# Decoder layer on one core: output projection as three products of parts, weights split as they land, and all engines in a new order

## The chip, the core and the metric

The kernel runs on one NeuronCore of a Trainium2 chip. The metric is device time in microseconds (us) of one execution, over several executions. An engine is called PE (TensorE, matrix products), ACT (ScalarE), DVE (VectorE), POOL (GpSimd) or SP (SyncE, which issues all the DMAs here).

## The reference, cut to what matters

Three sublayers, each with a residual and a layer norm without scale or offset: self-attention with a threshold, cross-attention over a context of 375 keys with 16 heads of 16, and a mixture of 8 linear experts, two for each token. 32 batches of 112 tokens, 256 channels, all float32.

```python
# x (32,112,256), ctx (32,375,256), mask (32,1,112,375)
probs = softmax(x @ x.T / 16); vac = sum of probs < 0.01; sparse = probs >= 0.01, renormalised
x = layernorm(x + sparse @ x + 0.01 * vac * column_sums(W))
q, k, v = x @ Wq + bq, ctx @ Wk + bk, ctx @ Wv + bv           # 16 heads of 16
attn = softmax(where(mask, -1e15, q @ k.T / 4)) @ v
x = layernorm(x + attn @ Wo + bo)
p = softmax(x @ Wr); two largest p_e of eight
x = layernorm(x + sum_e p_e * (x @ Wi[e] @ Wo[e]))
```

## The kernel before, in words

The whole layer is one program with the order of every engine written out by hand. Each engine runs `for it in range(FIRST, LAST + 1)` over a list of steps; `at(it + 2, K0)` means "the step K0 of batch it + 2", so one pass of the list holds steps of six batches in different stages. Batches are 112 tokens; the expert stage works on tiles of 128 tokens instead (28 tiles), so with `at_tile` one iteration in eight has no tile (`SPAN` is 8): the three interior ones are called short iterations below, the others full.

Steps of one batch, in the order of the data:

- **Self-attention.** `Sc` (PE, L1234), softmax and threshold on DVE and ACT, `PT`, `sparseT`, `att`, `x_cas`, `y1`, layer norm (`stats1`, `mom1` on DVE, `var1`, `rstd1` on POOL, `normalize_x1`), then `x1T`.
- **Projections.** Products that need float32 precision and run on 32-bit reduced operands (`f32r`) are made of three: a matrix is split into a high part (rounded) and a low part (the rest), and high by high, high by low and low by high are added. Keys `K0`, `K1` (L1280, L1292) and values `V0` to `V2` (L1303 to L1325) are such, with the context split by ACT (`high_context`, L673) and POOL (`low_context`, L527) and the weights split once by DVE (`split_weights`, L784). Queries `qT` (L1269) and the output projection `Wo` (L1363) are plain float32 matmuls.
- **Stacking.** ACT and DVE split keys and queries (`k_hi`, `k_lo`, `q_hi`, `q_lo`) and SP copies them into `k_stack` and `q_stack` so that one matmul of 96 rows does the three products of parts (`stack_keys`, L377, 3 DMAs for each of 4 pairs; `stack_queries`, L364, through DRAM). There is one `k_hi`, `k_lo`, so `k_hi0` of the next batch (L606) waits for all twelve copies. Row 97 of the stack holds the negated row maximum, which `neg_max_to_stack` (L386) brings.
- **Scores twice.** `scores` (L1183), 16 a batch, with `head` on DVE (L821) adding the mask and taking the maximum; `mx0`, `mx1` (L1336, L1342) transpose the maxima, `nmaxT0`, `nmaxT1` on ACT negate them. `score_block` (L1200), 12 a batch, makes the scores again transposed in one of two banks, on top of the mask that `lay_mask` (ACT, L552) has put there; `exponent` (ACT, L566) takes exp, `weigh_values` (L1218) multiplies by the values in two octets of 24 small matmuls.
- **Output.** `o_sb`, `oT`, `rden`, `o_norm`, `aT` (L1353), `attnT` (ACT, L683), `Wo`, `y2` (DVE, L970), layer norm, `x2T`, its split.
- **Experts.** `lg` and the gates, then `m0` to `m3` (L1396, six matmuls of 512 columns each) and eight `expert` steps on DVE (L1035).

Before the first batch `expert_product` (L1370) multiplies the two weight matrices of each expert (E0 to E7), ACT and DVE split the product (`high_expert`, L701, `low_expert`, L812). PE takes these at fixed places of the list: E0 to E4 ahead of the first scores, E5 to E7 later. `free` (L1169) makes a use of a PSUM bank wait until the last use was read, by the table `USES` (three banks G0 to G2).

The start of SP's list:

```python
L407                sp.wait_ge(weights_in, 16 * WEIGHTS)
L408                settle(sp)
L409                for e in range(EARLY):
L410                    expert_weights(e)
...
L424            rows(wq_sb, wq)
L425            columns(bq_col, bq)
L426            rows(wk_sb, wk)
L427            rows(wv_sb, wv)
```

## Time and profile before

| | |
|---|---|
| median of 3 runs | 766.76 us (766.58 to 767.17) |
| the profiled execution's own time | 766.06 us |
| its span, first to last instruction | 764.3 us |
| PE busy | 728.9 us, 95% |
| DVE busy | 644.8 us, 84% |
| ACT busy | 584.9 us, 77% |
| POOL busy | 195.9 us, 26% |
| mean granted clock of PE | 0.987 |
| DMA queues' share of 16 engines | 53.8% |

The page gives busy time by engine, 40 slices of the span, the chain of waits that ended last, and groups of instructions by line. Matmuls are pipelined: a matmul's own duration is longer than the distance to the next one. Where a matmul's price in a stream is wanted, the chain of waits gives it, since it follows from end to end.

### The profile page before, as it was taken

To read this page: it belongs to the slowest core of one execution; us is meant where nothing else is said; L and a number is where in the kernel's file an instruction comes from. 1 tells how busy PE (TensorE), PEld (TensorE's weight loads), DVE (VectorE), ACT (ScalarE), POOL (GpSimd) and SP (SyncE) were. 2 spreads that over 40 slices of the span, in tenths; PEclk is the share of its full clock that TensorE was granted. 3 is DMA by queue.
4 is the path that set the end of the run, shared out by engine and by line. 5 is a ranking of instruction groups with operands and counts; after the bars stand their busy time and mean duration, and the time that the engine had idled before them with its cause. 6 is when DMAs were issued, how large, how long until landed. Compare 5 with 4: busy or idle time off the path is not lost.

```text
span 764.3 us, 21722 instructions
## 1 busy us (share of the span) xinstructions
PE 728.9 (95%) x7176; PEld 648.4 (85%) x7176; DVE 644.8 (84%) x2562; ACT 584.9 (77%) x1447; POOL 195.9 (26%) x288
## 2 busy tenths in 40 slices
PE   4879999999999999999999999999999999999986
PEld 3767888899899888898998888989988989898764
DVE  2667788999999988899999988999999988998866
ACT  1448897787888797878887798888887888888750
POOL 4223221233232131332321232323212332231001
PEclk8989999999999999999999999999999999999998
DMA  8657665556554566555455665655456566544200
GB/s 245 182 151 201 171 165 128 160 148 163 136 156 135 136 167 166 143 157 142 139 154 130 166 173 152 161 130 160 132 133 162 153 169 168 133 109 114 66 21 27
DMA packets 75663, 110.87 MB, mean 145 GB/s; under 512 B 14224, under 2 KB 59168, under 8 KB 75552
## 3 DMA queue, kind: packets, MB, share of 16 engines
q1 hardware_dynamic: 75552, 109.49, 53.8%
q8 instruction: 58, 0.95, 0.6%
q14 instruction: 53, 0.43, 0.2%
HBM read 50.23 MB, written 18.35 MB: 90 GB/s over the span
## 4 chain that ended last, share of the span: by engine, by line
PE 84%; SPq 5%; DMA 4%; ACT 3%; issue 2%; DVE 2%; POOLq 0%; POOL 0%; DVEq 0%; ACTq 0%
PE psum L1405 21%; PE psum L1197 11%; PE psum L1228 10%; PE psum L1212 10%; PE psum L1299 4%; PE psum L1288 4%; PE psum L1366 3%; PE psum L1275 3%; PE psum L1332 3%; DMA k_stack<-k_hi 3%; PE psum L1321 3%; PE psum L1310 3%; SPq L383 2%; PE psum L1350 2%; PE psum L1250 1%
## 5 line engine op out<-in xcount | busy, mean ns | idle before, releaser
L830 DVE CUSTOM_DVE_ANT_0 scores_left<-psum,mask_add 112x375 f32<-112x375 f32 x512 | 267.0, 542 | 38.9 <-PE psum L1197 35.2
L576 ACT ACTIVATE probsT<-psum 125x448 f32<-125x448 f32 x384 | 200.6, 538 | 19.5 <-PE psum L1212 18.9
L561 ACT ACTIVATE psum<-mask_u 125x448 f32<-125x448 uint8 x384 | 204.3, 544 | 2.2
L1197 PE MATMUL psum<-k_stack,q_stack 96*112 96x376 f32 x512 | 190.1, 374 | 5.6 <-issue 3.6
L1212 PE MATMUL psum<-q_stack,k_stack 97*125 97x224 f32 x768 | 153.8, 281 | 3.0 <-ACT psum L561 2.6
L1212 PEld LDWEIGHTS psum<-q_stack,k_stack 97*125 97x125 f32 x768 | 132.5, 188 | 14.3 <-ACT psum L561 4.7
L529 POOL TENSOR_TENSOR ctx_lo<-ctx_sb,ctx_hi 128x752 fp32r<-128x752 f32 x32 | 57.9, 1810 | 328.8 <-ACT ctx_hi L675 328.8
L1046 DVE SCALAR_TENSOR_TENSOR late<-psum,gate,late 128x256 f32<-128x256 f32 x224 | 107.9, 482 | 31.0 <-PE psum L1405 19.7
L1197 PEld LDWEIGHTS psum<-k_stack,q_stack 96*112 96x112 f32 x512 | 91.8, 180 | 18.6 <-issue 11.2
L1405 PE MATMUL psum<-we_hi,x_hi 128*128 128x512 f32 x224 | 90.0, 402 | 0.6 <-DVE gate_nmax L992 0.6
L1405 PE MATMUL psum<-we_lo,x_hi 128*128 128x512 f32 x224 | 89.0, 397 | 0.0
L1405 PE MATMUL psum<-we_hi,x_lo 128*128 128x512 f32 x224 | 89.0, 397 | 0.0
L1228 PE MATMUL psum<-probsT,v_sb 125*17 125x112 f32 x3072 | 86.0, 260 | 1.3 <-ACT probsT L576 1.3
L1228 PEld LDWEIGHTS psum<-probsT,v_sb 125*17 125x17 f32 x3072 | 69.8, 97 | 10.3 <-ACT probsT L576 1.6
L496 POOL TENSOR_SCALAR var_eps<-moments 112x1 f32<-112x1 f32 x32 | 7.0, 218 | 189.0 <-DVE moments L906 189.0
L1405 PEld LDWEIGHTS psum<-we_hi,x_lo 128*128 128x128 f32 x224 | 42.6, 190 | 10.1
L1405 PEld LDWEIGHTS psum<-we_hi,x_hi 128*128 128x128 f32 x224 | 42.8, 191 | 5.7 <-DVE gate_nmax L992 0.7
L1405 PEld LDWEIGHTS psum<-we_lo,x_hi 128*128 128x128 f32 x224 | 42.7, 191 | 5.5
L616 ACT ACTIVATE k_hi<-psum,bk_col 128x375 fp32r<-128x375 f32 x32 | 18.4, 575 | 36.2 <-PE psum L1288 24.9
L830 DVE DVE_READ_ACCUMULATOR2_ANT nmax<- 112x1 f32 x512 | 42.2, 82 | 0.0
L524 POOL TENSOR_SCALAR mask_add<-mask_u 112x375 f32<-112x375 uint8 x32 | 37.9, 1186 | 2.6
L1275 PE MATMUL psum<-x1T,wq_sb 128*128 128x112 f32 x256 | 34.4, 278 | 0.0
(159 smaller groups left out, 1558.2 us busy)
## 6 DMA issues: line engine op xcount, KB each, us to landing
k_stack<-k_hi SPq DMA_DIRECT2D x256, 94.0 KB, 2.2
q_stack<-q_scratch SPq DMA_DIRECT2D x96, 224.0 KB, 3.6
ctx_sb<-in_context_T SPq DMA_DIRECT2D x32, 376.0 KB, 3.0
k_stack<-k_lo SPq DMA_DIRECT2D x128, 94.0 KB, 2.3
q_scratch<-q_lo SPq DMA_DIRECT2D x32, 224.0 KB, 2.2
q_scratch<-q_hi SPq DMA_DIRECT2D x32, 224.0 KB, 2.5
xT<-in_x_T SPq DMA_DIRECT2D x32, 112.0 KB, 2.8
x_sb<-in_x SPq DMA_DIRECT2D x32, 112.0 KB, 3.2
```

Of the source, the lines that this page charges most:

```text
L524: nc.gpsimd.tensor_scalar(mask_add[b % 2][:, :], mask_u8[b % MASKS][0:TOK, 0:KEYS], BIG, None, ALU.mult)\
L529: nc.gpsimd.tensor_tensor(ctx_lo[b % 2][:, :, :], ctx_sb[b % 2][:, :, :], ctx_hi[b % 2][:, :, :].bitcast(fp32), ALU.subtract)\
L561: nc.scalar.activation(psum[0:KP, ST_BANKS[i % 2], 0:4 * TOK].rearrange("p (h q) -> p h q", h=4), mask_u8[b % MASKS][:, KEYS + t * TOK:KEY ...
L576: nc.scalar.activation(probsT[:, place, i % KT, :], psum[0:KP, ST_BANKS[i % 2], 0:4 * TOK], ACT.Exp, scale=-1.0).then_inc(probs_ready, 1)
L830: nc.vector.tensor_tensor_reduce(scores_left[:, n % 2, :], psum[0:TOK, S_BANKS[n % 2], 0:KEYS], mask_add[b % 2][:, :], 1.0, 3.0e38, ALU.ad ...
L1046: nc.vector.scalar_tensor_tensor(out=mix[:, :], in0=bank_of[f"m{e // 2}"][0:ROWS, (e % 2) * DIM:(e % 2 + 1) * DIM], scalar=gates[t % 2][:, ...
L1197: nc.tensor.matmul(psum[0:TOK, S_BANKS[n % 2], 0:KEYS_EVEN], q_stack[s][0:96, pair, odd, c, :], k_stack[s][0:96, pair, c, :], start=True, ...
L1212: mm = nc.tensor.matmul(psum[0:KP, ST_BANKS[i % 2], 2 * e * TOK:2 * (e + 1) * TOK].rearrange("p (h q) -> p h q", h=2), k_stack[s][:, pair, ...
L1228: mm = nc.tensor.matmul(o_bank[32 * j:32 * j + HEAD_DIM + 1, group * TOK:(group + 1) * TOK], v_sb[b % STACKS][0:KP, t, 4 * group + j, :], ...
L1275: mm = nc.tensor.matmul(bank_of["qT"][:, r * TOK:(r + 1) * TOK], wq_sb[:, c, r * 128:(r + 1) * 128], x1T[:, c, :], start=(c == 0), stop=(c ...
L1288: mm = nc.tensor.matmul(bank_of["K0"][:, 0:KEYS_EVEN], w_part[:, c, 0 * 128:1 * 128], x_part[:, c, :], start=(n == 0), stop=(n == 3 * DC - 1))
L1405: mm = nc.tensor.matmul(bank_of[name][0:ROWS, 0:width], x_part[:, c, :], w_part[:, c, :], start=(n == 0), stop=(n == len(parts) - 1))
```

## The change

Four things, by name:

1. **`Wo` in three products of parts.** `wo_hi`, `wo_lo` are made once on DVE (`split_output`), `attnT` writes the high part `attn_hi`, a new DVE step `attn_rest` the low part `attn_lo`, and `Wo` is six `f32r` matmuls in place of two float32 ones.
2. **Weights split as each lands.** The loads of `wk` and `wv` have semaphores of their own and are issued earlier; `split_weights` becomes `split_keys` and `split_values`, with places far earlier in DVE's list. `wv_sb` lies in `scores_left`.
3. **Expert loads among the stack copies.** The loads of E0 to E7 stand in SP's loop. In their issue order E0 to E4 stay together, E5 and E7 keep their waits, E6 moves behind batch 0's copies.
4. **New orders of all engines**, with the table `USES`, a few waits dropped or moved to match, one iteration fewer in the labels, and for the last batch the mask laid by DVE (`lay_last`) in place of ACT.

```diff
-PRODUCT_PLACE = (0, 1, 2, 3, 4, 5, 6, 7)
+PRODUCT_PLACE = (0, 1, 2, 4, 3, 5, 6, 7)
...
-FIRST, LAST = -5, BATCH + 4
+FIRST, LAST = -5, BATCH + 3
...
             def load_context(b):
-                if b >= 2:
-                    sp.wait_ge(done["ctx_lo"], b - 1)
-                settle(sp)
...
             load_x(0)
             sp.dma_start(const_sb[:, :], consts).then_inc(consts_in, 16)
+            load_context(0)
+            rows(wk_sb, wk, wk_in)
             sp.dma_start(attn_wT[:, :, :], attn_w_T.rearrange("(c p) n -> p c n", p=128))\
               .then_inc(attn_w_in, 16)
-            load_context(0)
+            rows(wv_sb, wv, wv_in)
             rows(wq_sb, wq)
             columns(bq_col, bq)
-            rows(wk_sb, wk)
-            rows(wv_sb, wv)
...
             def attnT(b):
                 act.wait_ge(done["aT"], b + 1)
-                nc.scalar.activation(attn_T[:, :], bank_of["aT"][:, 0:DC * TOK], ACT.Copy).then_inc(done["attnT"], 1)
+                nc.scalar.activation(attn_hi[:, :], bank_of["aT"][:, 0:DC * TOK], ACT.Copy).then_inc(done["attnT"], 1)
...
+            def split_keys():
+
+                dve.wait_ge(wk_in, 16)
+                nc.vector.tensor_copy(wk_hi[:, :, :], wk_sb[:, :, :]).then_inc(split_done, 1)
+                dve.wait_ge(split_done, 1)
+                nc.vector.tensor_tensor(wk_lo[:, :, :], wk_sb[:, :, :], wk_hi[:, :, :].bitcast(fp32), ALU.subtract)\
+                  .then_inc(split_done, 1)
...
+            def split_output():
+
+                nc.vector.tensor_copy(wo_hi[:, :, :], wo_sb[:, :, :]).then_inc(split_done, 1)
+                dve.wait_ge(split_done, 6)
+                nc.vector.tensor_tensor(wo_lo[:, :, :], wo_sb[:, :, :], wo_hi[:, :, :].bitcast(fp32), ALU.subtract)\
+                  .then_inc(split_done, 1)
...
+            def attn_rest(b):
+                dve.wait_ge(done["attnT"], b + 1)
+                nc.vector.tensor_tensor(attn_lo[:, :], bank_of["aT"][:, 0:DC * TOK], attn_hi[:, :].bitcast(fp32),
+                                        ALU.subtract).then_inc(done["attn_lo"], 1)
+
+            def lay_last(b, i):
+
+                if i == 0:
+                    dve.wait_ge(mask_in[b % MASKS], turn(b, 1, MASKS))
+                dve.wait_ge(probs_ready, BLOCKS * b + i - 1)
+                t = i % KT
+                nc.vector.tensor_scalar(
+                    psum[0:KP, ST_BANKS[i % 2], 0:4 * TOK].rearrange("p (h q) -> p h q", h=4),
+                    mask_u8[b % MASKS][:, KEYS + t * TOK:KEYS + (t + 1) * TOK].unsqueeze(1).broadcast_to([KP, 4, TOK]),
+                    BIG, None, ALU.mult).then_inc(last_laid, 1)
...
             def Wo(b):
+                if b == 0:
+                    pe.wait_ge(split_done, 7)
                 free("Wo", b)
-                for c in range(DC):
-                    mm = nc.tensor.matmul(bank_of["Wo"][0:TOK, 0:DIM], attn_T[:, c * TOK:(c + 1) * TOK],
-                                          wo_sb[:, c, :], start=(c == 0), stop=(c == DC - 1))
+                for n, (c, attn, w_part) in enumerate(
+                        (c, *parts) for parts in ((attn_hi, wo_hi), (attn_hi, wo_lo), (attn_lo, wo_hi)) for c in range(DC)):
+                    mm = nc.tensor.matmul(bank_of["Wo"][0:TOK, 0:DIM], attn[:, c * TOK:(c + 1) * TOK],
+                                          w_part[:, c, :], start=(n == 0), stop=(n == 3 * DC - 1))
                 mm.then_inc(done["Wo"], 1)
```

Three places of the new orders. **PE, from the queries of batch 0 to the first scores.** The names: `x1T,wq_sb` is `qT`, `probsT` with 128x256 is an expert product (its weights lie in `probsT`), `xT` is `Sc`. Before:

```order
L1275 MATMUL psum<-x1T,wq_sb 128x112 [waits ax1T_done,weights_in]
L1377 MATMUL psum<-probsT 128x256 [waits k_lo0_done,expert_in3]
L1245 MATMUL psum<-const_sb,sparse 112x112 [waits q1_done,sparse_done]
L1377 MATMUL psum<-probsT 128x256 [waits k_lo1_done,expert_in4]
L1250 MATMUL psum<-x_sb,sparseT 112x256 [waits we_lo_done,sparseT_done]
L1310 MATMUL psum<-wv_hi,ctx_hi 125x256 [waits sparseT_done,setup_dve]
```

and now:

```order
L1339 MATMUL psum<-x1T,wq_sb 128x112 [waits ax1T_done,weights_in]
L1310 MATMUL psum<-const_sb,sparse 112x112 [waits q1_done,sparse_done]
L1444 MATMUL psum<-probsT 128x256 [waits k_lo0_done,expert_in2]
L1303 MATMUL psum<-xT0 112x112 [waits k_lo1_done,x_in0]
L1314 MATMUL psum<-x_sb1,sparseT 112x256 [waits sparseT_done]
L1385 MATMUL psum<-wv_hi,ctx_hi0 125x256 [waits self_exp_done,split_done]
L1374 MATMUL psum<-wv_hi,ctx_hi0 125x256 [waits y1_done,split_done]
L1444 MATMUL psum<-probsT 128x256 [waits v1_done,expert_in4]
L1444 MATMUL psum<-probsT 128x256 [waits v0_done,expert_in3]
```

The product of E2 moved from ahead of `K0` to behind `qT`, and those of E3 and E4 from between `qT` and the values to behind the values; all five still stand ahead of the first scores.

**ACT, the same stretch.** `we_hi` is `high_expert`, `q_sb` are `q0` and `q1`. Before:

```order
L599 ACTIVATE q_sb<-psum,bq_col 128x112 [waits qT_done,weights_in]
L703 ACTIVATE we_hi<-psum 128x2x256 [waits products_done]
L623 ACTIVATE q_sb<-psum,bq_col 128x112 [waits q0_done,weights_in]
L628 ACTIVATE q_hi<-q_sb,const_sb 128x224 [waits q1_done]
L603 ACTIVATE q_hi<-q_sb,const_sb 128x224
```

and now:

```order
L618 ACTIVATE q_sb<-psum,bq_col 128x112 [waits qT_done,weights_in]
L642 ACTIVATE q_sb<-psum,bq_col 128x112 [waits q0_done,weights_in]
L623 ACTIVATE q_hi<-q_sb,const_sb 128x224 [waits q1_done]
L646 ACTIVATE q_hi<-q_sb,const_sb 128x224
L689 ACTIVATE sparseT<-psum 112x112 [waits PT_done]
```

No expert product stands between the two halves of the queries any more.

**PE in the steady state, behind the first octet of values.** `const_sb,nmax` is `mx0`, `wv_hi,ctx_hi` at L1332 and L1396 is the first matmul of `V2`, `wr_parts` is `lg`. Before:

```order
L1197 MATMUL psum<-k_stack,q_stack 112x376 [waits max_ready]
L1332 MATMUL psum<-wv_hi,ctx_hi 125x256 [waits mixed]
...
L1389 MATMUL psum<-wr_parts,x_hi 128x16 [waits x2_lo_done]
...
L1339 MATMUL psum<-const_sb,nmax 8x112 [waits sparseT_done,max_ready]
```

and now:

```order
L1259 MATMUL psum<-k_stack,q_stack 112x376 [waits max_ready]
L1456 MATMUL psum<-wr_parts,x_hi 128x16 [waits x2_lo_done]
...
L1403 MATMUL psum<-const_sb,nmax 8x112 [waits sparseT_done,max_ready]
...
L1396 MATMUL psum<-wv_hi,ctx_hi 125x256 [waits mixed]
```

The values' third part `V2` moved from ahead of `mx0` to behind it.

## Rows read from the trace of the kernel before

**Rows 1.** The page, chain that ended last, shares of the span by engine

```profile
PE 84%; SPq 5%; DMA 4%; ACT 3%; issue 2%; DVE 2%; POOLq 0%; POOL 0%; DVEq 0%; ACTq 0%
```

**Rows 2.** Windows: stretch, us, busy us (count) of PE PEld DVE ACT POOL, clock, DMA

```profile
66.09:85.28 19.19, 18.96 (x209) 16.72 (x213) 14.74 (x58) 17.89 (x45) 5.27 (x7) 1.00 0.72 188
85.28:105.28 20.00, 18.93 (x210) 16.79 (x213) 15.53 (x63) 17.68 (x45) 5.28 (x7) 1.00 0.59 158
127.62:149.94 22.32, 22.32 (x229) 20.19 (x233) 20.41 (x83) 18.15 (x45) 5.93 (x9) 1.00 0.53 142
261.54:280.25 18.71, 17.46 (x201) 15.18 (x205) 16.08 (x66) 16.61 (x42) 5.92 (x9) 1.00 0.66 173
717.16:735.17 18.01, 16.64 (x182) 14.04 (x186) 13.88 (x54) 14.23 (x32) 1.56 (x4) 1.00 0.07 21
```

**Rows 3.** Chain of waits, one full iteration late in the run: start, us, what

```profile
701.52 0.72 PE psum L1310 x6
...
705.81 1.40 PE psum L1405 x6
...
707.58 0.22 PE psum L1212 x2
707.80 0.17 PE psum L1197
...
709.59 0.87 PE psum L1366 x4
```

**Rows 4.** Chain of waits, first short iteration

```profile
265.19 0.17 ACT nmaxT L581
...
272.45 3.59 DMA k_stack<-k_hi
...
276.15 0.57 ACT k_hi L616
...
280.25 1.27 PE psum L1228 x48
```

**Rows 5.** PE in time, start of the program: start, us, engine, line, operation, [idle before <-releaser]

```profile
19.47 0.95 PE L1238 MATMUL psum<-xT 128*112 128x112 f32 x4
22.29 1.89 PE L1377 MATMUL psum<-probsT 128*128 128x256 f32 x8
42.87 0.94 PE L1197 MATMUL psum<-k_stack,q_stack 96*112 96x376 f32 x2 [3.56 <-issue]
```

**Rows 6.** ACT and DVE in time, queries of batch 0

```profile
29.07 0.35 ACT L599 ACTIVATE q_sb<-psum,bq_col 128x112 f32<-128x112 f32 x1 [0.37 <-PE psum L1275]
31.25 0.35 ACT L623 ACTIVATE q_sb<-psum,bq_col 128x112 f32<-128x112 f32 x1
33.13 0.45 DVE L936 SCALAR_TENSOR_TENSOR q_lo<-q_sb,const_sb,q_hi 128x224 fp32r<-128x224 f32 x1
```

**Rows 7.** Chain of waits, batches 0 to 2

```profile
43.80 1.88 PE psum L1299 x6
...
81.61 1.03 PE psum L1299 x6
...
88.25 1.73 PE psum L1377 x8
90.11 0.26 ACT nmaxT L581
...
96.78 4.29 DMA k_stack<-k_hi
```

**Rows 8.** DVE in time: an instruction like attn_rest, and a write of 448 columns to PSUM

```profile
1.24 0.43 DVE L776 MEMSET psum<- 128x448 f32 x1
...
303.84 0.38 DVE L979 TENSOR_TENSOR x_lo<-psum,x_hi 128x224 fp32r<-128x224 f32 x1
```

**Rows 9.** Chain of waits, last batch

```profile
731.70 0.55 ACT probsT L576
...
732.28 0.56 ACT psum L561
```

More of the change, by code:

```diff
@@ L296, in at, with at_last, before_last @@
                 step(b, *which)
+        def at_last(b, step, *which):
+            if b == BATCH - 1:
+                step(b, *which)
+        def before_last(b, step, *which):
+            if live(b) and b < BATCH - 1:
+                step(b, *which)
         def at_tile(b, step, *which):
@@ L602, in q_hi0 @@
             def q_hi0(b):
[L603 to L604 removed]
+                act.wait_ge(done["q1"], b + 1)
+                nc.scalar.activation(q_hi[:, 0, :, :], q_sb[:, :, :], ACT.Copy, scale=head_masks[:, 0:1])
             def k_hi0(b):
@@ L864, in sparse_den @@
             def sparse_den(b):
+                dve.wait_ge(done["sparse"], b + 1)
                 nc.vector.tensor_scalar(sparse_denom[:, :], sparse_sum[:, :], 1e-9, None, ALU.add)\
```

481 lines of the change are left out of this document (255 added, 226 removed), and 19 rows, old and new, of tables (STEPS, USES).

## The prediction

> **What bounds the kernel now.** I read the page's chain of waits first, then windows cut from one start of a batch's first octet of value products to the next, and then the chain inside those windows. The chain is 84% PE, with SP's queue 5% and DMAs 4% [rows 1]: the reader is to see that PE's own work is the bound nearly everywhere, and that the rest is one kind of wait. The windows show where it sits. In a full iteration PE is busy 22.32 of 22.32 us, DVE 20.41, ACT 18.15 [rows 2]; the following iterations have the same length. A short iteration, which has no expert products, lasts 18.71 us with PE busy 17.46; the other two short ones lasted 18.4 and 18.6, worked out the same way. The intervals between batches 0 and 1 and between 1 and 2 last 19.19 and 20.00 us. So there are three regimes: 25 or so full iterations where only less PE work helps, three short ones and the first two that follow another chain, and a start and a tail.
>
> The other chain [rows 4] goes so: `nmaxT0` of the next batch releases SP, SP then issues twelve DMAs at some 0.6 us each, the last copy of keys lands 3.59 us after its issue, and only then `k_hi` of the batch after may be written, at 276.15; 4.1 us later the next octet starts. From 265.36 to 276.15 are 10.8 us in which the length does not depend on PE.
>
> **The output projection.** Today a batch's `Wo` takes 0.87 us of the chain; six split products of the same moving width (256 columns, weights of 125 columns where the new ones have 112) take 0.72 us as a value product [rows 3]. I take 0.72, so 0.15 us a batch. It counts where PE is the bound: 25 full iterations and the last two batches, 27 x 0.15 = **-4.1 us**. Like and like, so the bounds are narrow: -4.8 with all 32, -3 if entering and leaving it costs a little. Two float32 matmuls are four records here, against six. The Trainium skill (FP8 and Floating Point Precision, TensorE Precision Notes) says that true FP32 takes 4 passes through the array. By that rule eight passes become six, `Wo` would take 0.87 x 6/8 = 0.65 us, and the term would be -5.9 us. The value products are the nearer row, so the term stays.
>
> New on DVE is `attn_rest`, by the like instruction 0.38 us [rows 8], once a batch. DVE has 22.32 - 20.41 = 1.9 us free in a full iteration [rows 2], so I cost it nothing; its cover is that slack, and if it is gone the iteration grows by up to 0.38 us. It also lies on the path from `aT` to `Wo`. In a full iteration two blocks, one score and `m1` (0.22 + 0.22 + 0.17 + 1.40 = 2.0 us) stand between them, as before, against `attnT`, about as long as the 0.35 of `q0` [rows 6], the `expert` step ahead of `attn_rest`, no more than 0.5, and 0.38: about 1.3 us. In a short iteration `m1` is missing and `Wo` may wait 0.5 us, off the path, since SP's chain ends later. The split of `wo` on DVE is two instructions, some 1.1 us, once, in a start where DVE is mostly idle.
>
> **The short iterations.** Two moves act on that chain [rows 4]. `V2` (0.72 us) now stands behind `mx0`, and on ACT `nmaxT0` ahead of two exponents and `v2`. Today `nmaxT0` ends 3.8 us after the octet's start (261.54 to 265.36); the new order needs the octet (1.27 and a wait of about 0.2 on leaving it), one score, `mx0` and what ACT has ahead: about 2.3 us, -1.5. Behind `nmaxT0` SP issues the same twelve DMAs. Against it, the octet now stands behind block 9 rather than block 8, and behind `PT`, so ACT has another exponent, a mask and the first half of the queries to do after `k_hi`: +0.7. Net -0.8 for each of three, **-2.4 us**. Bounds: 0, if `q_lo0`, which now stands later in DVE's list, holds SP, and -1.8 each, where ACT's own 16.61 us of work becomes the length.
>
> **The start.** The reader is to see that PE sits idle 3.56 us before the first scores at 42.87 [rows 5], and that `q_lo0` ends at 33.58 [rows 6]: 9.3 us of copies lie between. So it is the queries of batch 0 that count. The new order takes from ahead of them one `Sc` (0.76 of its 0.95 in the chain), which now runs while PE waits for E0's weights, and the product of E2 (1.89). On ACT the two halves of the queries start at 29.07 and 31.25, with E3's `high_expert` and its product between; now they follow each other, 0.35 apart: -1.8. Sum -4.5, and the first scores at 38.4. The products of E2 to E4 are all still ahead of them, 1.9 us each [rows 5], so PE is busy until about 35.5 and no longer the cause. The splitting of weights by itself is worth nothing in this sum: `K0` of batch 0 waited for E2 and not for them, and DVE's earlier place makes it wait there for `wv` and biases (about 12 us), which delays `sparse` and `att` of batch 0; these must be done by E0's product at 15.9, and are by about a microsecond. The loads of E0 to E4 come in the same order as now, so their move in the code is costed at nothing; the cover is that E0 waits for the same weights.
>
> The shorter idle time should leave the clock alone: K1 of batch 1 took 1.88 us against 1.03 later [rows 7], -0.8. `mx0` stands earlier there too, -0.5. E6 now stands ahead of batch 0's first octet, 1.73 us of which I count 1.0, since PE waits there for ACT anyway: +1.0. Between batch 0's first octet and batch 2's are 39.19 us today [rows 2]; E6 has left that stretch and E7 no longer stands ahead of `mx0`, where it delays the chain of 90.11 to 101 directly [rows 7]. I take both at the length of a short iteration as forecast (17.9) plus 0.6 for an expert's copies on ACT and 0.3 for E7: 36.7, **-2.5**. The start sums to -4.5 - 0.8 - 0.5 + 1.0 - 2.5 = **-7.3 us**, between -3 (the query chain alone, half of it lost again) and -11 (both early intervals at 16.6 us of ACT work).
>
> **The tail.** From 717.16 to 735.17 PE is idle 1.4 us, and from there on ACT's exponent and mask alternate, 0.55 and 0.56 us, with PE waiting for both [rows 9]. The mask goes to DVE, which has no row for it: a plain write of 448 columns takes 0.43 [rows 8], ACT's own 0.56. I take 0.55. Ten of twelve fall in the stretch where DVE is busy 13.88 of 18.01 us: 13.9 + 5.5 is more than 18, so DVE may bind there, then ACT is rid of 0.5 us a block. Net **-0.5 us**, between +2 and -3.
>
> **Sum.** -4.1 - 2.4 - 7.3 - 0.5 = -14.3. The profiled execution took 766.06 us (span 764.3), so 751.8; the median of the runs is 766.76, 0.7 above it. I say **752 us**.
>
> **Rivals.**
>
> 1. *Only the projection is shorter, the orders exchange one wait for another.* For it: SP's twelve DMAs are unchanged, and their 10.8 us are the larger part of a short iteration [rows 4]. Against it: the 3.56 us of idle PE have a cause that is plainly moved. 766.1 - 4.1 = 762. Chance 0.11.
> 2. *The start gains half*, because copies of keys 0 and 3 now stand ahead of the queries' in SP's queue (six DMAs, 3.6 us) and because DVE waits for `wv` early. Then -3.5 in place of -7.3, and with short iterations at -0.4: 757. Chance 0.17.
> 3. *Fewer passes count as such.* 27 x 0.22 instead of 27 x 0.15: 750. This is the rule cited above, by its page. Chance 0.05.
> 4. *Slower: DVE's list becomes the bound of the full iterations.* `attn_rest` stands between heads 14 and 15 and waits for ACT; heads 15 and 0, `mx1`, and the experts' steps queue behind it, and PE's scores wait for the heads. DVE goes from 91% to 93% busy, and a wait in its middle can no longer be made good. The sum turns when a full iteration loses 14.3 / 25 = 0.57 us; at 1 us each it is 752 + 25 = 777. Against it: by the places of the new lists every head is 0.3 us or more ahead of the score that needs its bank. The Trainium skill (TensorE: Matmul & The Clock Gate, Part 1) states that DVE's queue is strict FIFO; the trace agrees, no DVE instruction starts out of order. Chance 0.05.
> 5. *The change does not do what it says.* Expert loads "among the stack copies": by the order of SP only E6's and E7's are. That part can have no effect of its own, and nothing in the sum rests on it. It gives no time of its own.
>
> **Numbers.** The forecast has 0.62, the rivals 0.11, 0.17, 0.05 and 0.05. The range of 746 to 760 takes in the forecast's own bounds (a start of -11 and short iterations of -1.8 give 745, a start of -4 and a tail of +2 give 757.5) and rivals 2 and 3; outside are rivals 1 and 4 and the forecast's edges, together under 0.2. 0.2% is 1.5 us, about what a measurement of this kernel can tell from no change. Faster by over that: 0.62 + 0.11 + 0.17 + 0.05 less a little for many small stalls in full iterations, 0.93; within it 0.02; slower 0.05.
>
> **What would show it.** `Wo` at 0.70 to 0.74 us in the chain and full iterations of 22.15 to 22.2 us with PE never idle: the first term. A short iteration of 17.9, `nmaxT0` 2.3 us behind the octet's start: the second. First scores at 38.4, first octet of batch 2 at 97 to 99: the third. Full iterations over 22.4 with PE waiting for heads or for `attn_lo` would make the prediction wrong, and so would first scores after 41; a start of the first scores before 36 would mean that the copies were not the bound that I take them for.

## The result, and the profile after

The changed kernel takes 764.68 us in the median of 20 runs (761.47 to 770.83), the kernel before 766.86 beside it: a ratio of 0.9965 with an interval of 0.9948 to 0.9982. It is faster, by 2 us where I said 14, and outside my range. The profiled execution took 765.01 us with a span of 763.1; that of before had 764.3.

Windows of the changed kernel, cut as in [rows 2] from one first octet to the next (stretch, us, busy us of PE PEld DVE ACT POOL, clock, DMA). In order: batches 0 to 1, 1 to 2, a short iteration, a full one, a second short one, and batches 30 to 31:

```profile
65.23:83.49 18.26, 17.59 (x201) 15.50 (x200) 15.64 (x60) 16.85 (x43) 5.29 (x7) 1.00 0.68 186
83.49:102.76 19.27, 19.10 (x208) 16.97 (x207) 15.79 (x61) 18.19 (x46) 5.26 (x7) 1.00 0.62 163
259.09:278.30 19.21, 17.99 (x201) 15.46 (x200) 16.37 (x66) 17.05 (x44) 6.99 (x10) 1.00 0.67 170
300.63:322.95 22.32, 22.32 (x228) 20.14 (x227) 21.14 (x84) 18.09 (x47) 6.35 (x9) 1.00 0.55 148
434.56:452.54 17.98, 17.59 (x200) 15.42 (x199) 16.15 (x66) 17.29 (x44) 6.98 (x10) 1.00 0.66 175
714.56:733.02 18.46, 17.24 (x180) 13.79 (x179) 17.54 (x61) 8.94 (x22) 1.56 (x4) 1.00 0.07 19
```

The full iteration still has 22.32 us, all of them PE's, and VectorE's share has grown from 20.41 to 21.14 us. The three short iterations are 19.21, 17.98 and 18.73, a sum of 55.92 where before has 55.87. By stages, after less before: to batch 2's first octet -2.45 us, from there to batch 29's -0.63, from there to the end **+1.94**; together -1.1, the difference of the spans.

In time, PE's output projection and the score that stands two steps ahead of it, scores 15 (row one):

```profile
311.26 0.43 PE L1259 MATMUL psum<-k_stack,q_stack 96*112 96x376 f32 x1
...
312.92 0.40 PE L1433 MATMUL psum<-wo_hi,attn_hi 128*112 128x256 f32 x2
313.16 0.40 PE L1433 MATMUL psum<-wo_lo,attn_hi 128*112 128x256 f32 x2
313.40 0.39 PE L1433 MATMUL psum<-wo_hi,attn_lo 128*112 128x256 f32 x2
```

The projection runs from 312.92 to the next step at 313.63, 0.71 us where the chain of before had 0.87 [rows 3]. So the projection did what was forecast, and the gain is lost again in the same iteration. Scores 15 took 0.27 us to the next step instead of 0.17: it waited for VectorE's head 13. What VectorE (and GpSimd) did ahead of head 13:

```profile
307.98 1.81 POOL L548 TENSOR_TENSOR ctx_lo<-ctx_sb,ctx_hi 128x752 fp32r<-128x752 f32 x1 [2.71 <-ACT ctx_hi L693]
307.99 0.08 DVE L861 DVE_READ_ACCUMULATOR2_ANT nmax<- 112x1 f32 x1
307.99 0.42 DVE L922 BATCH_NORM_STATS2 stats<-y 112x6 f32<-112x256 f32 x1
...
308.39 0.16 DVE L1058 FIND_INDEX8 top_i<-top_p,gate_p 128x8 uint32<-128x8 f32 x1
...
308.58 1.24 DVE L1062 CAST top_f<-top_i 128x8 f32<-128x8 uint32 x1
...
310.66 0.53 DVE L861 CUSTOM_DVE_ANT_0 scores_left<-psum,mask_add 112x375 f32<-112x375 f32 x1
```

A conversion of eight numbers in each partition takes 1.24 us. It ends at 309.82, when GpSimd's `ctx_lo` (the low part of the context) ends (309.79). Its group in the changed kernel, and in the kernel before (busy, mean ns of one):

```profile
L1062 DVE CAST top_f<-top_i 128x8 f32<-128x8 uint32 x28 | 30.1, 1075 | 1.0
```
```profile
L1017 DVE CAST top_f<-top_i 128x8 f32<-128x8 uint32 x28 | 8.6, 306 | 1.0
```

In the kernel before ACT's `high_context`, which `ctx_lo` waits for, stands further up, and no cast meets `ctx_lo`. My theory was that `ctx_lo` holds the cast up (the hold, called D in the runs); its first rival was that TensorE's own new order eats the 0.16 us (P).

### The profile page after: what moved, and what is told of

It is laid out like the page before. It is cut to its first block and busy times, and to the rows that moved or that the text cites. A ratio compares the mean times of both kernels' runs of the same rounds, so it can differ in the third digit from the quotient of the medians.

```text
span 763.1 us, 21852 instructions
## 1 busy us (share of the span) xinstructions
PE 731.1 (96%) x7240; PEld 648.6 (85%) x7240; DVE 675.3 (88%) x2608; ACT 578.7 (76%) x1435; POOL 205.7 (27%) x288
## 5 line engine op out<-in xcount | busy, mean ns | idle before, releaser
L861 DVE CUSTOM_DVE_ANT_0 scores_left<-psum,mask_add 112x375 f32<-112x375 f32 x512 | 271.2, 540 | 27.3 <-PE psum L1259 22.3
L1259 PE MATMUL psum<-k_stack,q_stack 96*112 96x376 f32 x512 | 196.8, 388 | 6.4 <-DVE nmax L861 2.3
L580 ACT ACTIVATE psum<-mask_u 125x448 f32<-125x448 uint8 x372 | 200.2, 554 | 3.0
L1277 PE MATMUL psum<-q_stack,k_stack 97*125 97x224 f32 x768 | 143.4, 280 | 2.3 <-DVE psum L949 1.4
L1277 PEld LDWEIGHTS psum<-q_stack,k_stack 97*125 97x125 f32 x768 | 122.2, 188 | 9.4 <-ACT psum L580 3.0
L1259 PEld LDWEIGHTS psum<-k_stack,q_stack 96*112 96x112 f32 x512 | 90.0, 176 | 24.9 <-issue 14.0
L523 POOL TENSOR_SCALAR var_eps<-moments 128x1 f32<-128x1 f32 x28 | 6.1, 218 | 207.9 <-DVE moments L961 207.9
L703 ACT ACTIVATE attn_hi<-psum 128x224 fp32r<-128x224 f32 x32 | 11.4, 357 | 40.1 <-PE psum L1421 40.1
```

The lines of the kernel that those rows point to most:

```text
L580: nc.scalar.activation(psum[0:KP, ST_BANKS[i % 2], 0:4 * TOK].rearrange("p (h q) -> p h q", h=4), mask_u8[b % MASKS][:, KEYS + t * TOK:KEY ...
L703: nc.scalar.activation(attn_hi[:, :], bank_of["aT"][:, 0:DC * TOK], ACT.Copy).then_inc(done["attnT"], 1)
L861: nc.vector.tensor_tensor_reduce(scores_left[:, n % 2, :], psum[0:TOK, S_BANKS[n % 2], 0:KEYS], mask_add[b % 2][:, :], 1.0, 3.0e38, ALU.ad ...
L1259: nc.tensor.matmul(psum[0:TOK, S_BANKS[n % 2], 0:KEYS_EVEN], q_stack[s][0:96, pair, odd, c, :], k_stack[s][0:96, pair, c, :], start=True, ...
L1277: mm = nc.tensor.matmul(psum[0:KP, ST_BANKS[i % 2], 2 * e * TOK:2 * (e + 1) * TOK].rearrange("p (h q) -> p h q", h=2), k_stack[s][:, pair, ...
```

## The experiments

Thirteen variants were run. "Full" is the median interval between first octets of full iterations, "short" the three short ones. The ratio is to the kernel before on the same chip.

| kernel | full, us | short, us | ratio, 95% interval |
|---|---|---|---|
| before | 22.32 | 18.71, 18.44, 18.72 | 1 |
| changed | 22.32 | 19.21, 17.98, 18.73 | 0.9965, 0.9948 to 0.9982 |
| cast_later | 22.20 | 19.16, 19.05, 19.37 | 0.9946, 0.9924 to 0.9967 |
| wo_fp32 | 22.50 | 18.86, 18.89, 18.01 | 1.0032, 1.0012 to 1.0053 |
| orders_only | 22.38 | 19.32, 19.36, 18.12 | 1.0007, 0.9993 to 1.0020 |
| only_wo | 22.27 | 19.13, 19.10, 19.64 | 1.0024, 1.0006 to 1.0042 |
| ctx_earlier | 23.12 | 19.50, 19.21, 19.46 | 1.0205, 1.0174 to 1.0236 |
| rest_twice | 22.50 | 18.58, 18.42, 19.26 | 1.0033, 1.0016 to 1.0050 |
| cast_two_inputs | 22.32 | 18.97, 17.98, 18.53 | 0.9983, 0.9964 to 1.0002 |
| q_out_first | 22.39 | 18.33, 18.05, 18.27 | 0.9992, 0.9973 to 1.0011 |
| cast_q_out | 22.28 | 18.40, 18.90, 18.27 | 0.9942, 0.9922 to 0.9961 |
| short_q | 22.32 | 18.29, 18.03, 18.28 | 0.9924, 0.9906 to 0.9943 |
| start_q | 22.32 | 18.44, 18.04, 18.92 | 0.9944, 0.9920 to 0.9968 |
| mask_on_act | 22.32 | 18.75, 19.05, 19.45 | 0.9931, 0.9908 to 0.9954 |
| all_four | 22.20 | 18.32, 18.01, 18.30 | **0.9876**, 0.9854 to 0.9899 |

`cast_two_inputs` has the changed kernel's order and intervals, and 0.9983 where that has 0.9965: 0.2% is what one kernel's ratio moves from chip to chip, so I lean on the traces' intervals and use ratios for what is larger.

### Where the projection's gain went

**cast_later**, VectorE's list:

```
-                at_tile(it - 2, top_f)
                 at(it - 1, rden)
                 at(it + 2, mom1)
-                at_tile(it - 2, gate_b)
                 at(it - 1, o_norm)
-                at_tile(it - 2, gate_a)
                 at_last(it, lay_last, 2)
                 at(it, head, 13)
+                at_tile(it - 2, top_f)
+                at_tile(it - 2, gate_b)
+                at_tile(it - 2, gate_a)
```

> The changed kernel with top_f, gate_b and gate_a of VectorE moved behind head 13 (rden, mom1, o_norm and head 13 now come ahead of them), nothing else. Theory D (VectorE's cast is held by GpSimd's ctx_lo, 1.24 us instead of 0.17, head 13 comes late, and scores 15 of TensorE waits): the cast now begins where ctx_lo (307.98 to 309.79 in a full iteration) is nearly over and takes 0.2 to 0.5 us, scores 15 follows at 0.17 instead of 0.26, a full iteration falls from 22.32 to 22.15 to 22.25 and the run to 760 to 763 us. Theory P (the 0.16 us of the output projection are spent by the new order of TensorE's own steps, the entries and exits of the octets above all): the cast is short but a full iteration stays at 22.30 to 22.33 and the run at 764.7.

The cast now begins at 308.05 with `ctx_lo` from 306.49 to 308.30, and takes 0.27 us (the row of a full iteration's window, and the instruction):

```profile
299.13:321.30 22.17, 22.17 (x228) 20.14 (x227) 20.58 (x84) 18.10 (x47) 6.29 (x9) 1.00 0.55 149
```
```profile
308.05 0.27 DVE L1062 CAST top_f<-top_i 128x8 f32<-128x8 uint32 x1
```

A full iteration has 22.20 us, 0.12 less: step by step, scores 15 takes 0.17 us instead of 0.26 and `aT` 0.12 instead of 0.17. The edit moves two more small instructions besides the cast, so by itself it does not say that all of the 0.12 is the hold's; ctx_earlier below shows scores 15 without them. The run gained less than forecast: its three short iterations were 1.7 us longer in sum than the changed kernel's (below).

**wo_fp32** and **orders_only** take the projection back out; orders_only has cast_later's edit as well:

```
-                nc.scalar.activation(attn_hi[:, :], bank_of["aT"]...
+                nc.scalar.activation(attn_T[:, :], bank_of["aT"]...
...
-                at(it - 1, attn_rest)
...
-                        (c, *parts) for parts in ((attn_hi, wo_hi), (attn_hi, wo_lo), (attn_lo, wo_hi)) for c in range(DC)):
...
+                for c in range(DC):
+                    mm = nc.tensor.matmul(bank_of["Wo"][0:TOK, 0:DIM], attn_T[:, c * TOK:(c + 1) * TOK],
+                                          wo_sb[:, c, :], start=(c == 0), stop=(c == DC - 1))
```

> The changed kernel with the output projection back in its two fp32 products: attnT is one fp32 copy, attn_rest is gone, and the weights are still split at the start. If the three products of parts are worth what the step lost (0.86 to 0.70 us start to start), a full iteration rises from 22.32 to 22.48 and the run by some 4 us to 768 to 769. If VectorE's list sets the pace (it loses the 0.38 us of attn_rest here), a full iteration stays at 22.3 or falls, and the run stays at 763 to 765.

> The changed kernel with the output projection back in two fp32 products (no attn_rest) and with top_f, gate_b and gate_a behind head 13, so that what is left of the change in a full iteration is the new order alone, without its hold. A full iteration is 22.32 us in the kernel before, 22.32 in the changed one, 22.20 without the hold, 22.50 with fp32 projection and hold. If the parts are apart, this one has 22.32 + 0.04 = 22.36 (the new order costs TensorE 0.04, the projection gives 0.16, the hold takes 0.12). If attn_rest itself fills VectorE and costs as well, this one has 22.30 to 22.33; if the hold costs only in company with attn_rest, it has 22.45 to 22.50.

```profile
301.59:324.07 22.48, 22.48 (x227) 20.07 (x226) 21.07 (x83) 18.12 (x47) 6.35 (x9) 1.00 0.56 147
```

22.50 and 22.38 us. With 22.32 and 22.20 these make a square whose sides agree: the projection in parts, `attn_rest` included, gives 0.18 us with the hold and 0.18 without it; the cast's old place costs 0.12 with either projection; and what is left, the new order of all engines, costs 0.06 over the kernel before. Where in the order the 0.06 lies no run shows. 22.32 + 0.06 + 0.12 - 0.18 = 22.32. For orders_only I had said 22.36 if the parts are apart; of its three cases that is the nearest.

**only_wo** is the kernel before with the projection in parts alone (its line in VectorE's list; the products and the split of `wo` are those of the change):

```
+                at(it - 1, attn_rest)
                 at(it + 3, rsum)
                 at_tile(it - 2, expert, 0)
...
```

> The kernel before with the output projection in three products of parts alone: wo_hi and wo_lo split once behind expert 1 of iteration -1, attn_rest on VectorE right behind head 15, all other orders as before. My sum's first term says 0.15 us in each of 27 iterations: a full iteration of 22.32 falls to 22.15 to 22.18 and the run to 762.5 to 763. If attn_rest stands in the way (VectorE's heads 0 to 2 of the next batch come 0.38 us later, or the projection waits for it), a full iteration stays at 22.3 and the run at 766 to 767.

22.27 us, and no gain in the run: 0.05 of the projection's 0.16. Set beside before step by step (median start to start over four iterations), `Wo` falls from 0.87 to 0.71, and K0, which waits for `y2`, rises from 1.03 to 1.10, and one score ahead of `qT` from 0.17 to 0.23. So most of it is taken back in two steps that wait for VectorE, at this place of `attn_rest`, behind head 15. The run's time says nothing on that: its trace loses 3.3 us already ahead of batch 2's first octet, and why is open.

**rest_twice** doubles the disputed cost:

```
+                nc.vector.tensor_tensor(bv_wide[:, :, :].rearrange("p c t -> p (c t)"), bank_of["aT"][:, 0:DC * TOK], attn_hi[:, :].bitcast(fp32),
+                                        ALU.subtract)
                 nc.vector.tensor_tensor(attn_lo[:, :], bank_of["aT"][:, 0:DC * TOK], attn_hi[:, :].bitcast(fp32),
```

> The changed kernel with one more subtraction of 0.38 us on VectorE ahead of attn_rest in every batch, written to bv_wide, which nobody reads any more; the output is the same. My prediction said that VectorE's slack of 1.9 us per iteration covers attn_rest at nothing. If so, the second one costs at most 0.05 us in a full iteration (22.32 to 22.37) and the run stays under 766. If VectorE's time at this place is on the path (head 15, or the projection waiting for attn_lo), a full iteration becomes 22.6 to 22.7 and the run 772 to 775.

```profile
301.88:324.37 22.49, 22.49 (x228) 20.13 (x228) 21.45 (x85) 18.13 (x47) 6.35 (x9) 1.00 0.53 147
```

22.50 us, so 0.31 us more work on VectorE (21.14 to 21.45) lengthens the iteration by 0.18, while it is still idle 1.0 us in each. Neither of my numbers, but the first case is out: VectorE's idle time does not cover more work at this place. Step by step, `Wo` takes 0.75 us instead of 0.71, the blocks behind it 0.54 instead of 0.51, and `m2` 1.49 instead of 1.39. That is the price of the second subtraction; the first one cost nothing here, since the projection in parts gives 0.18 us of the iteration, no less than the 0.15 that `Wo` itself is shorter.

### What holds the cast

**ctx_earlier** comes at it from GpSimd's side, by ACT's list:

```
                 at(it, v2)
+                at(it + 2, high_context)
                 before_last(it, lay_mask, 0)
...
                 at(it - 1, o_sb)
-                at(it + 2, high_context)
```

> The changed kernel with ACT's high_context moved five steps up, right behind v2 (before: between nmaxT0 and exponent 10), so that GpSimd's ctx_lo runs some 2 us earlier and is over when VectorE's cast begins. Theory D: the cast takes 0.17 to 0.4 us, a full iteration falls to 22.15 to 22.25, the run to 760 to 763; unless the 0.75 us of high_context now delays exponent 0 or o_sb behind it. Theory P: cast short, a full iteration at 22.30 to 22.33, the run at 764.7.

The cast is short again (0.17 us), and the full iteration 23.12 us, much longer than either theory had it. VectorE in time, beside `ctx_lo` from 313.00 to 314.97:

```profile
312.89 0.41 DVE L977 TENSOR_SCALAR late<-late,moments,rstd 128x256 f32<-128x256 f32 x1
313.22 2.03 DVE L909 SCALAR_TENSOR_TENSOR x_cas<-w_sum,vac_scaled,x_sb 112x256 f32<-112x256 f32 x1
315.17 0.15 DVE L1043 RECIPROCAL gate_r<-gate_sum 128x1 f32<-128x1 f32 x1
```

`ctx_lo` now meets `x_cas` (0.48 us elsewhere) and holds it for 2.03. The hold has found another instruction, a larger one, and with two inputs.

The same trace holds a control. In the first full iteration behind each short stretch (batches 2, 10, 18 and 26) `x_cas` begins 0.1 us ahead of `ctx_lo`, where in most others it begins 0.2 behind. It then keeps its 0.48 us, and `ctx_lo` is the one that takes longer, 2.04 us for 1.81. GpSimd and VectorE there, and that iteration beside the next:

```profile
290.71 2.04 POOL L548 TENSOR_TENSOR ctx_lo<-ctx_sb,ctx_hi 128x752 fp32r<-128x752 f32 x1 [8.60 <-ACT ctx_hi L693]
290.61 0.48 DVE L909 SCALAR_TENSOR_TENSOR x_cas<-w_sum,vac_scaled,x_sb 112x256 f32<-112x256 f32 x1
```
```profile
285.56:307.84 22.28, 22.28 (x228) 20.20 (x227) 19.73 (x79) 18.03 (x46) 4.81 (x6) 1.00 0.55 146
307.84:330.95 23.11, 22.77 (x228) 20.19 (x227) 21.92 (x84) 18.12 (x47) 6.54 (x9) 1.00 0.55 143
```

These four iterations have 22.26 to 22.30 us, the 19 other full ones 23.11 to 23.25 (batch 28's aside, at 21.95); in the changed kernel the same four have 22.32 to 22.34 like the rest. So the hold of one instruction costs 0.8 us, with all orders the same. Neither `x_cas` nor the cast is held in the four, and VectorE's list is the changed kernel's; scores 15 takes 0.17 us in them, where the changed kernel has 0.26. So that part of the 0.12 us is the hold's own.

**cast_two_inputs** exchanges the instruction and leaves all else:

```
-                nc.vector.tensor_copy(top_float[:, :], top_index[:, :])
+                nc.vector.tensor_tensor(top_float[:, :], top_index[:, :], top_index[:, :], ALU.max)
```

> The changed kernel with one instruction exchanged at its place: top_f is written by a tensor_tensor of top_index with itself (maximum) instead of the copy that converts. No order changes. Theory D (the one-input copy of VectorE is held while GpSimd's ctx_lo runs; instructions with two inputs beside it keep their times): top_f takes 0.15 to 0.2 us instead of 1.08 on average, a full iteration falls from 22.32 to 22.20 as in cast_later, the run by 2 to 3 us. Rival W (VectorE waits there for something else and the cast's time only shows it, or any instruction at this place is held): the exchanged instruction takes about 1.1 us too, full iterations stay at 22.32.

```profile
309.57 1.81 POOL L548 TENSOR_TENSOR ctx_lo<-ctx_sb,ctx_hi 128x752 fp32r<-128x752 f32 x1 [2.71 <-ACT ctx_hi L693]
...
310.17 1.23 DVE L1062 TENSOR_TENSOR top_f<-top_i 128x8 f32<-128x8 uint32 x1
```

1.23 us, and 22.32 for the iteration. My theory in that form, that only one-input copies are held, fell. What the rows allow is this: beside `ctx_lo`, the copy that converts and `tensor_scalar` from and to SBUF are held, and so are instructions that read two tensors from SBUF (`x_cas`, the exchanged `top_f`). `normalize_out`'s `tensor_scalar`, 0.41 us elsewhere, took 1.65 to 1.87 in the three cases where it met `ctx_lo` in ctx_earlier. Those that read PSUM or one SBUF tensor in another way keep their times (in the changed kernel the 24 `FIND_INDEX8`, 20 `BATCH_NORM_STATS2`, 11 heads and 5 `o_norm` that began while `ctx_lo` ran), and so did, once each in ctx_earlier, a copy from PSUM (0.42 us) and a `tensor_scalar` of a single column (0.15). The Trainium skill (SBUF — State Buffer, Who interferes with whom) says much the same: VectorE and GpSimd share a pair of ports, which one instruction holds to its end, and VectorE needs it in its two-port modes, which copy, cast and tensor_scalar can enter, and, against a GpSimd instruction that reads SBUF, with two SBUF inputs. The trace agrees, at 1.24, 1.23 and 2.03 us. I had not brought it to bear: I followed where `high_context` went on ACT, and not what `ctx_lo` would then stand beside.

### The short iterations and the start

**q_out_first**, VectorE and SP:

```
                 at(it + 1, q_lo1)
+                at(it + 1, q_lo0)
...
-                at(it + 1, q_lo0)
...
-                at(it + 1, neg_max_to_stack, 0)
                 at(it + 2, high_queries_out)
-                at(it - 1, move_head)
                 at(it + 2, low_queries_out)
+                at(it + 1, neg_max_to_stack, 0)
+                at(it - 1, move_head)
```

> The changed kernel with the queries sent out earlier: on VectorE q_lo0 stands right behind q_lo1 (before: behind head 9), and on SP q_hi and q_lo go out ahead of the copy of nmaxT0. Theory Q (in an iteration without the experts' work the chain q_lo0, q_lo out, q_stack, scores 0 of the next batch ends last: q_lo0 ended at 262.58, scores 0 began at 272.01 after 0.41 idle): the chain starts 1.3 to 1.5 us earlier, the three short iterations fall from 19.21, 17.98 and 18.73 to 17.9 to 18.2 each, the intervals 0 to 1 and 1 to 2 from 18.26 and 19.27 to about 18.0 and 18.6, and the run by 2 to 3 us to 762; full iterations stay at 22.3. Rival K (k_stack 2, the last copy, or SP's own list ends last): the short iterations stay at a sum of 55.5 to 56, the run at 764.7. Rival N (nmaxT0's copy, now behind both, delays block 0): full iterations above 22.35.

The short iterations fall to 18.33, 18.05 and 18.27, as theory Q said; full ones rise to 22.39: with `q_lo0` ahead of head 8, `Sc` takes 0.45 us instead of 0.39 in every full iteration, and the score ahead of it some hundredths more. The profile of the changed kernel shows why its own short iterations differ so much among themselves. SP in time, a long one and the short one of 17.98 us:

```profile
262.74 0.36 SPq L367 DMA_DIRECT2D q_scratch<-q_hi  x1
263.22 1.34 SPq L373 DMA_DIRECT2D q_scratch<-q_lo  x1
...
438.22 0.36 SPq L367 DMA_DIRECT2D q_scratch<-q_hi  x1
438.69 0.37 SPq L373 DMA_DIRECT2D q_scratch<-q_lo  x1
```

The same issue takes 1.34 and 0.37 us, `q_stack` follows 7.4 and 6.5 us behind the octet, and in the long one PE waits 0.41 us for `q_stack` and ACT 1.52 for `k_stack`. Such long issues, over 0.8 us for one DMA, occur on SP 37 times in the kernel before and 37 times in the changed one, once in some 21 us, on any kind of transfer. Whether one falls on this chain goes a long way to decide the iteration. In the nine traces with the new orders and the queries at the changed kernel's place for these iterations, six of the nine short iterations without a long issue up to the end of `q_stack`'s take 17.97 to 18.43 us, and all 18 with one 18.44 to 19.49. The other three, at 19.05 to 19.21, have another cause. With the queries out earlier the chain has room for a long issue: short_q below has one in each of its three, at 18.02 to 18.29.

**short_q** makes that edit in iterations without experts alone (`early(it)` says which):

```
+                if early(it):
+                    at(it + 1, q_lo0)
```

> The changed kernel with q_out_first's edit only in iterations that have no experts' work (0 to 2, 10, 18, 26, the last). q_out_first cut the short iterations from a sum of 55.92 to 54.65 and lengthened the full ones from 22.32 to 22.41. If the lengthening is q_lo0 ahead of head 8 on a VectorE that has no slack there, full iterations go back to 22.32 while the short ones stay at 18.0 to 18.4: the run at 762 to 763 where the changed kernel has 764.7. If the short iterations' length hangs on where SP's own stalls of 1 to 2 us fall and not on this chain, their sum stays at 55 to 57.

22.32 us, and 18.29, 18.03 and 18.28 for the three short iterations, where the ten kernels without the edit, the changed one among them, spread from 17.98 to 19.64. Both halves of the first case came in; the ratio is 0.9924.

**cast_q_out** has the two edits shown for cast_later and q_out_first:

> The changed kernel with both edits: top_f, gate_b and gate_a behind head 13 (alone: 22.20 per full iteration, but short iterations of 19.16, 19.05 and 19.37), and the queries out earlier. If the two causes are apart, the full iterations are at 22.20 and the short ones at 17.9 to 18.3: together 2.7 us from the first and 3 from the second, against the changed kernel about 759 to 760. If the short iterations are set by something else, it comes out at cast_later's time, 764 on this chip, 2 us under the changed kernel.

22.28 rather than 22.20, and one short iteration of 18.90; my sum of 759 to 760 was not reached (0.9942, no better than cast_later). The 22.28 is no clash of the two repairs: q_out_first alone costs 0.07 in a full iteration, 22.20 + 0.07 = 22.27, and `Sc` again takes 0.45 us instead of 0.39. I had left that cost out of the sum. Why one short iteration has 18.90 is open, and the clock's fall in the tail (last section) lengthened this trace besides.

**start_q** does the same for batch 0 alone:

```
                 at(it + 2, stack_keys, 0)
+                if it == -2 and early(-1):
+                    at(it + 2, high_queries_out)
+                    at(it + 2, low_queries_out)
                 at(it + 2, stack_keys, 3)
```

> The changed kernel with the queries of batch 0 alone sent out earlier: q_lo0 right behind q_lo1 on VectorE (ahead of bo_row and the router's weights), and on SP q_hi and q_lo out between the copies of keys 0 and keys 3 (in the changed kernel six copies of keys, 27.07 to 30.84, stand ahead of them; q_out_first moved only VectorE's part here and its first scores stayed at 40.18). If SP's queue of copies sets the first scores, q_hi leaves at about 28.9 instead of 30.95 and the first scores come at 38.3 to 38.8 instead of 40.2, the first octet 1 to 1.5 us earlier. If the transfers' own speed or keys 1 and 2 at the end of the queue set it, the first scores stay at 40 or heads 1 to 3 wait for their keys, and the first octet stays at 65.

The first scores came at 39.59, the first octet at 66.19, later than the changed kernel's 65.23. `all_four` has the edit too and its first scores at 40.04. So this repair gives nothing that I can show. The first scores come 0.09 us behind the landing of the third `q_stack` DMA in all six traces below. They keep a nearly fixed distance from the end of `k_lo1`, from which SP's queue starts:

| | before | changed | q_out_first | short_q | start_q | all_four |
|---|---|---|---|---|---|---|
| `k_lo1` ends | 29.35 | 26.98 | 27.11 | 26.74 | 27.02 | 26.44 |
| first scores | 42.87 | 40.22 | 40.18 | 39.87 | 39.59 | 40.04 |
| between | 13.5 | 13.2 | 13.1 | 13.1 | 12.6 | 13.6 |

The changed kernel's part of it in time, SP ahead of the first scores and PE (the last row):

```profile
27.07 0.60 SPq L395 DMA_DIRECT2D k_stack<-k_hi  x1
...
30.24 0.59 SPq L395 DMA_DIRECT2D k_stack<-k_hi  x1
30.95 0.51 SPq L367 DMA_DIRECT2D q_scratch<-q_hi  x1
31.57 0.39 SPq L373 DMA_DIRECT2D q_scratch<-q_lo  x1
...
33.92 2.39 SPq L384 DMA_DIRECT2D q_stack<-q_scratch  x3
```
```profile
16.66 3.78 PE L1444 MATMUL psum<-late 128*128 128x256 f32 x8 [1.58 <-DMA late<-in_wout]
...
40.22 0.57 PE L1259 MATMUL psum<-k_stack,q_stack 96*112 96x376 f32 x2 [1.48 <-issue]
```

`q_lo0` ended at 30.34, but `q_hi` could leave only at 30.95, behind six copies of keys. Wherever the queries stand in it, SP has nine copies of keys and two of queries to issue before it is through with `q_stack`. A long issue falls on that queue in the changed kernel (1.44 us, inside the row of 2.39), as in q_out_first, short_q and all_four. It does not in start_q, nor in cast_later, which has 12.4 us between without the edit: so start_q's 12.6 goes with the missing long issue and not with the repair.

### The tail

**mask_on_act** undoes `lay_last`: the twelve masks of batch 31 are ACT's again and `score_block` waits for `mask_laid` alone:

```
-                before_last(it - 1, lay_mask, 4)
+                at(it - 1, lay_mask, 4)
...
-                at_last(it - 1, lay_last, 8)
```

> The changed kernel with the mask of the last batch laid by ACT as in the other batches (lay_last is gone, the twelve lay_mask of batch 31 are back in ACT's list). From batch 28's first octet to the end the changed kernel takes 69.1 us where the kernel before takes 67.2. If the 12 lay_last of 0.62 us on VectorE cause it, the stretch falls to 67 to 67.8 and the run by 1.5 to 2 us to 763; if the new orders cause it (VectorE's list with heads, transposes and normalizations), the stretch stays at 69 and the run at 764.7; if ACT was the bound that lay_last removed, the stretch rises by 1 to 3 us.

Windows from the first octet of batch 30 on, then from that of batch 31 to the end: mask_on_act, then all_four, which has this edit too; below them the changed kernel's and q_out_first's last stretch, both with `lay_last`, and the group of `lay_last` in the changed kernel.

```profile
719.67:737.33 17.66, 16.74 (x180) 13.64 (x179) 13.04 (x51) 13.60 (x32) 1.56 (x4) 1.00 0.08 23
737.33:765.90 28.57, 19.30 (x171) 15.01 (x170) 17.43 (x59) 4.91 (x14) 3.11 (x8) 0.89 0.06 18
```
```profile
710.50:728.13 17.63, 16.71 (x179) 13.62 (x178) 13.27 (x51) 13.60 (x32) 1.56 (x4) 1.00 0.08 23
728.13:756.90 28.77, 19.51 (x171) 15.19 (x170) 17.50 (x59) 4.92 (x14) 3.13 (x8) 0.90 0.06 18
```
```profile
733.02:763.14 30.12, 20.80 (x171) 16.14 (x170) 18.30 (x61) 3.93 (x12) 3.12 (x8) 0.87 0.06 19
```
```profile
733.17:761.87 28.70, 19.36 (x171) 15.11 (x170) 18.32 (x61) 3.94 (x12) 3.11 (x8) 0.89 0.06 20
```
```profile
L949 DVE TENSOR_SCALAR psum<-mask_u 125x448 f32<-125x448 uint8 x12 | 7.2, 618 | 0.3 <-ACT probsT L595 0.3
```

In the first of the two stretches the changed kernel has 18.46 us, and no trace with `lay_last` has less: it costs 0.8 us there. Each takes 0.62 us on a VectorE that is then busy 17.54 of 18.46, while ACT, which it was to relieve, is busy 8.94. In the last stretch its cost is not shown. q_out_first and cast_later keep `lay_last` and have 28.70 and 28.84 us, about what the two without it have; the other nine that keep it have 30.1 to 31.6, and TensorE's granted clock goes with the length: 0.85 to 0.87 in the three traces of 30.1 to 30.3 us, 0.79 in the six of 31.5 to 31.6, and 0.89 to 0.91 in the two short ones. Whether `lay_last` makes that fall of the clock likelier (none of the four traces without it has it) no run settles. From batch 29's first octet to the end the changed kernel has 69.1 us and mask_on_act 68.2, of which 1.5 are the clock's in the interval before these two (last section).

**all_four** puts cast_later's, short_q's, start_q's and mask_on_act's edits together:

> The changed kernel with the four repairs together: top_f, gate_b and gate_a behind head 13, the queries of batch 0 and of the iterations without experts out earlier, and the last batch's mask on ACT. From the single runs: full iterations 22.20 (-0.12 in each of 24 = -2.9), short ones 54.7 instead of 55.9 (-1.3), start -1 to -1.5, tail -0.8 (0 if TensorE's clock falls around 715). Sum -5.5 to -6.5 against the changed kernel: 758.5 to 759.5 where that has 765. If the repairs take the same slack, or a repair moves ctx_lo onto another one-input instruction of VectorE, it comes to 761 to 763.

758.64 us in the median beside 767.89 of the kernel before, 1.24% faster, and 0.9% faster than the changed kernel by their ratios. Its span is 756.9; full iterations have 22.20 us, short ones 18.32, 18.01 and 18.30, and from batch 29's first octet to the end (my expectations call it batch 28's) there are 66.95 us where the changed kernel has 69.1 and the kernel before 67.2.

## Why the prediction was wrong

Of -14.3 us forecast, the traces show -1.1. Term by term:

- **Projection, -4.1.** The size of the product's gain was right or a little low: 0.18 us in each full iteration (wo_fp32 against the changed kernel, and orders_only against cast_later), with `attn_rest` in it, so that "I cost it nothing" came true at that place. The reason given, 1.9 us of free VectorE time, did not: it is a sum of idle time and no slack at a place, as rest_twice (0.18 for one more) and only_wo show. The failed step is "every head is 0.3 us or more ahead of the score that needs its bank", with which I priced the new orders at nothing in a full iteration. Head 13 came late, behind a cast that I had priced at its old time; its place cost 0.12 us and the rest of the new order 0.06, and the two take back the whole 0.18.
- **Rival 4** (VectorE's list becomes the bound) was near the mechanism, a head that comes late, but by the cast's hold and not by `attn_rest`. I let it decide only at 0.57 us an iteration, where 0.18 was enough to use up the projection. I gave it 0.05.
- **Short iterations, -2.4.** They came to +0.05. `nmaxT0` did come earlier, 2.8 us behind the octet's start where before has 3.9 and I had 2.3. The failed step is that I counted this as the length's gain. The bound that I had named for 0, "if `q_lo0`, which now stands later in DVE's list, holds SP", is what happened, with the luck of SP's long issues on top: short_q sends the queries out earlier and gets 18.0 to 18.3, against my 17.9.
- **Start, -7.3.** It came to -2.45. The failed step is "9.3 us of copies lie between [`q_lo0` and the scores]. So it is the queries of batch 0 that count". The copies lie behind `k_lo1`, 13.2 us of them, and `k_lo1` moved by 2.37 us: that is the 2.65 us of the first scores, nearly. `q_lo0` itself ended 3.24 us earlier, where I had 4.5, in part since E0's product began 0.76 us later, waiting for its weights; and start_q shows that queries sent out still earlier change nothing. The clock's part was right: K1 of batch 1 took 1.04 us instead of 1.88. Iteration 0 then lost 1.9 us again, E6's product (1.54) and a wait for batch 1's `q_stack` of 1.35 us where before had 0.60. The intervals to batch 2 gained 1.66 of the 2.5.
- **Tail, -0.5.** From batch 30's first octet on it came to +1.40, within my bound of +2, and the interval ahead of it to +0.55, which all_four has too and no run explains. The failed step is the choice within "DVE may bind there, then ACT is rid of 0.5 us a block": VectorE did bind, at 0.62 us where I took 0.55, and what ACT was rid of was worth nothing. That is 0.8 us in the stretch from batch 30 to 31. The last stretch's +0.96 goes with a lower granted clock (0.87 against 0.90).

Rivals 1 and 2, in which part of the gain is lost, were nearer than my forecast, at 762 and 757, and both still too fast: their common assumption, that the projection's gain would survive, failed.

## What to carry to other kernels

Idle time of an in-order engine covers new work only where it stands; ask what the instruction behind it releases, and whether that is already late. When a scheduler moves one engine's instruction, look also at what the two engines beside it will then run at the same moment: here a GpSimd subtraction of 1.81 us kept the cast, `normalize_out` or `x_cas`, whichever came behind its start, until its own end or a little beyond, however small that one was. And where a queue of DMAs stands between producer and user, the time can count from the first instruction that the queue waits for and not from the last one that enters it. Last, compare a stage over several traces before you price it: the last stretch here has 28.7 to 31.6 us under one and the same order of its work.

## What I had not expected of the hardware

**SP's long issues.** A DMA issue takes 0.4 to 0.7 us, and about once in 21 us one takes 0.8 to 2.2 us, on no fixed transfer, in both traces (counted: issues recorded at over 0.8 us for one DMA). What causes it no run here shows.

**The clock in the tail.** PE waits in batch 30 for two heads, 1.16 and 0.33 us, in short_q and in mask_on_act alike. Behind them TensorE's granted clock stays at 1.00 in short_q and falls to 0.50 for about 3.4 us in mask_on_act, 1.2 GHz for 2.4. One row of each, at nearly the same point of the program:

```profile
710.00:711.00 1.00, 1.00 (x6) 0.78 (x6) 0.83 (x5) 0.64 (x2) 0.00 (x0) 1.00 0.00 0
```
```profile
716.00:717.00 1.00, 1.00 (x4) 0.84 (x3) 1.00 (x4) 0.87 (x2) 0.00 (x0) 0.50 0.00 0
```

That makes the interval 22.02 us instead of 20.57. Five of the thirteen traces of the changed order and its variants show it (wo_fp32, mask_on_act, rest_twice, cast_q_out, start_q). The clock goes with the spread of one kernel's runs, 761.5 us at a mean clock of 0.991 and 766 at 0.983. Why equal waits cost it in one trace and not in another is open.

**A hold in the start.** `x1`'s `TENSOR_SCALAR` took 2.77 us at 18.72, beside a GpSimd memset of 2.60 at 18.74; 0.40 us is its usual time. It cost PE nothing that shows: PE had products to run and did not idle before 26.6.
